# Wider weight strips and separate rail blocks in the last feed-forward, single loads in layer 0, and a split of the retention copies

**Profiler page.** The page is one execution under the profiler, slowest core; times in us unless marked ns, Lnnn a source line. Parts: engine busy times, 40 slices in busy tenths (PEclk is TensorE's granted clock), DMA queues, the critical chain, the costliest instruction groups (busy, mean ns, idle before and its releaser), DMA issues. The chain is left out here.

```text
span 10526.9 us, 92040 instructions; the slowest of 8 cores (10451.1 to 10526.9 us)
## 1 busy us (share of the span) xinstructions
PE 7201.6 (68%) x25254; PEld 2602.1 (25%) x25254; DVE 2399.9 (23%) x3952; ACT 2269.7 (22%) x3847; POOL 1119.4 (11%) x1176
## 2 busy tenths in 40 slices
PE   4888856758888577615778988946664366666664
PEld 1222212222222122202333433412221122222221
DVE  2221221122222301131111111120102133333333
ACT  3222230133322310221111211211111311111111
POOL 2000010020000100130011211220001200000002
PEclk9666678876666688857889999967776578888886
DMA  2110001110001011101112112111011011111110
GB/s 81 17 17 15 15 13 21 22 22 17 11 17 19 8 23 21 16 32 22 23 27 43 25 31 43 25 36 31 16 24 46 5 25 17 17 18 18 17 17 34
DMA packets 108780, 249.56 MB, mean 24 GB/s; under 512 B 13632, under 2 KB 49120, under 8 KB 104416
## 3 DMA queue, kind: packets, MB, share of 16 engines
q0 software_dynamic: 99584, 190.01, 11.1%
q1 hardware_dynamic: 8720, 53.68, 1.4%
HBM read 407.91 MB, written 25.72 MB: 41 GB/s over the span
## 5 line engine op out<-in xcount | busy, mean ns | idle before, releaser
L549 PE MATMUL pb<-A,WR 128*128 128x512 bf16 x5120 | 1379.7, 424 | 745.5 <-DMA WR<-ffn 181.2
L1588 DVE TENSOR_TENSOR SX<-SX,pb 128x512 f32<-128x512 f32 x1024 | 704.5, 688 | 1353.5 <-PE pb L1580 1351.9
L549 PEld LDWEIGHTS pb<-A,WR 128*128 128x128 bf16 x5120 | 533.8, 106 | 1592.8 <-issue 1170.5
L1580 PE MATMUL pb<-A,WR 128*128 128x512 bf16 x2048 | 630.3, 452 | 299.0 <-DMA WR<-wcT 219.2
L1580 PE MATMUL pb<-A,PP 128*128 128x512 bf16 x2048 | 623.7, 448 | 301.2 <-DMA PP<-wcT 221.2
L937 PE MATMUL pb<-MB,PP 128*64 128x512 bf16 x1280 | 751.9, 624 | 19.0 <-DVE MB L973 19.0
L952 PE MATMUL pb<-PP 64*128 64x512 bf16 x1280 | 705.0, 585 | 26.9 <-ACT MB L967 13.0
L1061 PE MATMUL pb<-A,WR 128*128 128x512 bf16 x2048 | 521.4, 422 | 197.7 <-DMA WR<-ffn 197.7
L1542 ACT ACTIVATE A<-pb 128x512 bf16<-128x512 f32 x512 | 305.7, 597 | 1569.0 <-PE pb L1534 1566.8
L1431 PE MATMUL pb<-A,WR 128*128 128x512 bf16 x2048 | 495.7, 408 | 157.6 <-DMA WR<-fc 157.6
L973 DVE TENSOR_TENSOR MB<-pb,PF 128x512 bf16<-128x512 f32 x512 | 354.3, 692 | 890.7 <-PE pb L937 843.0
(11 more groups left out here) (163 smaller groups left out, 6242.5 us busy)
## 6 DMA issues: line engine op xcount, KB each, us to landing
A<-fc POOLq DMA_DIRECT2D x8, 4096.0 KB, 22.5
WR<-w POOLq DMA_DIRECT2D x36, 512.0 KB, 5.3
WR<-ffn POOLq DMA_DIRECT2D x32, 512.0 KB, 5.3
WR<-ffn POOLq DMA_DIRECT2D x64, 256.0 KB, 4.1
A<-xpark SPq DMA_DIRECT2D x4, 4096.0 KB
WR<-fc POOLq DMA_DIRECT2D x32, 512.0 KB, 5.3
WR<-wcT POOLq DMA_DIRECT2D x64, 256.0 KB, 4.0
PP<-wcT POOLq DMA_DIRECT2D x64, 256.0 KB, 4.0
```

What stands on the lines that cost most here:

```text
L549: st=(kt == 0), sp=(kt == Kt - 1): e.matmul(bank[:, 0:512], sl[:, kt * 128:kt * 128 + 128], rhs, start=st, stop=sp),
L1580: sp=(ci == 3): e.matmul(bank[:, 0:512], sl[:, ci * 128:ci * 128 + 128], self.A2[:, half * 8192 + ci * 2048 + nb * 512: half * 8192 + ci * ...
L1588: e.tensor_add(self.SX[:, dt * T + nb * 512:dt * T + nb * 512 + 512], self.SX[:, dt * T + nb * 512:dt * T + nb * 512 + 512], bank[:, 0:512 ...
```

**Starting point.**

| what | before |
|---|---|
| time, median of 5 runs | 11064.1 us (10803.88 to 11106.82) |
| the profiled execution's own time | 10528.43 us |
| its span, slowest core (core 2) | 10526.9 us |
| TensorE matmuls busy | 7201.6 us (68%) |
| VectorE, ScalarE busy | 2399.9 us (23%), 2269.7 us (22%) |
| mean granted TensorE clock, core 2 | 0.767 |
| landing of a `wcT` load of 256 KB, median | 4.0 us |
| landing of an `ffn` load of 512 KB, median | 5.3 us |
| 2,048 matmuls 128x512 of L1372 with no idle time before them | 452.5 us |

**Task.**

```python
# layer 0, attention block: two inner layers of retention and a feed-forward
scores = jnp.einsum('bhld,bhmd->bhlm', q, k) * D[None]   # D: causal decay
ret = jnp.einsum('bhlm,bhmd->bhld', scores, v)
...
h = jax.nn.gelu(h @ ffn1_w[i] + ffn1_b[i], approximate=False) @ ffn2_w[i] + ffn2_b[i]
...
# layer 1, feed-forward block ("rails": 64 groups of 16 features, 4 heads)
y = jnp.einsum('btri,hrij->bthrj', xr, rail_maker)
z = jnp.einsum('bthrj,hrkj->bthrk', y, rail_up_proj)
h = jax.nn.gelu(z.reshape(b, t, -1), approximate=False)  # 16384 features
out = h @ w_cproj.T                                      # back to 1024
```

**Patch.**

1. `proj` pairs its loads only where it goes over all tiles (`mt_range` is None). The calls for `ffn1`, with a range of 8 tiles, now load each strip by itself.
2. In the retention, every second copy below the diagonal is made by VectorE and no longer by ScalarE.
3. In the last feed-forward the chunks go in 16 groups of 8. A strip is 8 blocks wide, 8 matmuls accumulate in PSUM, the ring has 12 slots of twice the size, and the rail matmuls and Gelus of a group all stand ahead of its main matmuls, with 4 PSUM banks in turn and the whole of `A2` as their target.

```diff
@@ -226,7 +226,7 @@
     h["upT"] = np.ascontiguousarray(
         inputs["L1_ffn_rail_up_proj"].transpose(3, 0, 1, 2))
     wct = np.ascontiguousarray(inputs["L1_ffn_w_cproj"].T)
-    wct = wct.reshape(32, 4, 128, 8, 128).transpose(0, 3, 2, 1, 4)
+    wct = wct.reshape(16, 8, 128, 8, 128).transpose(0, 3, 2, 1, 4)
     h["wcT"] = np.ascontiguousarray(wct)
     return h
 
@@ -502,7 +502,7 @@
         banks = banks or self.pb[0:4]
         s_w = b.sem(wsem)
         dtok = [None] * (len(mts) if mt_range is not None else Mt)
-        pair_ok = (nslot % 2 == 0 and len(mts) > 1)
+        pair_ok = (mt_range is None and nslot % 2 == 0)
 
         def issue_dma(i):
             if pair_ok:
@@ -962,12 +962,18 @@
                         st = sT[i % LK]
                         stg = self.bank_guard(st, ("sTm", i % LK))
                         off = mc - 4 * nb
-                        if off < 0:
+                        if off < 0 and i % 2 == 0:
                             b.emit("scalar", lambda e, sb=sb, st=st:
                                    e.activation(st, sb[:, 0:512], AF.Copy),
                                    wait=(mmt,) + stg)
                             self.bank_done(sb, self.s_act.tok())
                             evtok[i] = self.s_act.tok()
+                        elif off < 0:
+                            b.emit("vector", lambda e, sb=sb, st=st:
+                                   e.tensor_copy(st, sb[:, 0:512]),
+                                   wait=(mmt,) + stg)
+                            self.bank_done(sb, self.s_dve.tok())
+                            evtok[i] = self.s_dve.tok()
                         else:
                             b.emit("vector", lambda e, sb=sb, st=st, off=off:
                                    e.tensor_mul(
@@ -1496,91 +1502,73 @@
                 b.dma("sync", dst, mcv[:, :, :, a, par, :])
         b.wait("sync", (b.sem("dma_sync").tok(),))
         b.block()
-        wc = b.inp("wcT", (32, FT, 128, 4, 128))
+        wc = b.inp("wcT", (16, FT, 128, 8, 128))
         s_w = b.sem("s_wld")
-        NCS = 16
-        csl = [self.WR[:, i * 512:(i + 1) * 512] for i in range(8)] + \
-            [self.PP[:, i * 512:(i + 1) * 512] for i in range(8)]
-
-        def issue_c(gi):
-            if gi % 2 == 1:
-                return
-            sidx = gi % NCS
-            w = (self.bank_guard(None, ("cs", sidx))
-                 + self.bank_guard(None, ("cs", sidx + 1)))
-            if sidx < 8:
-                dst = self.WR[:, sidx * 512:(sidx + 2) * 512]
-            else:
-                dst = self.PP[:, (sidx - 8) * 512:(sidx - 6) * 512]
-            b.dma("gpsimd",
-                  dst.rearrange("p (t kt m) -> p t kt m", t=2, kt=4),
-                  wc.ap()[gi // FT, gi % FT:gi % FT + 2].rearrange(
-                      "t p kt m -> p t kt m"),
-                  wait=w, sem=s_w)
-
-        for gi in range(NCS):
-            issue_c(gi)
-        self._cnxt = NCS
-        h_done = [None] * 33
-        rail_q = []
-
-        def rail_item(cg, ci, nb, first):
-            c = cg * 4 + ci
-            pt_x = (c % 32) // 4
-            half = cg % 2
-            bk = self.pb[4 + (ci * NB + nb) % 2]
-            w0 = self.ln_done if (cg == 0 and ci == 0 and nb == 0) else ()
-            b.emit("tensor", lambda e, c=c, nb=nb, bk=bk, pt_x=pt_x:
-                   e.matmul(
-                bk[:, 0:512], self.A3[:, c * 128:c * 128 + 128],
-                self.A1[:, pt_x * T + nb * 512:pt_x * T + nb * 512 + 512],
-                start=True, stop=True),
-                wait=w0 + self.bank_guard(bk), inc=((self.s_pe, 1),))
-            ptk = self.s_pe.tok()
-            a2g = self.bank_guard(None, ("A2h", half)) if first else ()
-            b.emit("scalar", lambda e, ci=ci, nb=nb, bk=bk, half=half:
-                   e.activation(
-                self.A2[:, half * 8192 + ci * 2048 + nb * 512:
-                        half * 8192 + ci * 2048 + nb * 512 + 512],
-                bk[:, 0:512], AF.Gelu), wait=(ptk,) + a2g)
-            self.bank_done(bk, self.s_act.tok())
-
-        def queue_rail(cg):
-            first = True
-            for ci in range(4):
+        csl = [self.WR[:, i * 1024:(i + 1) * 1024] for i in range(4)] + \
+            [self.PP[:, i * 1024:(i + 1) * 1024] for i in range(8)]
+        NCS = len(csl)
+        for cg in range(16):
+            mc_guard = self.bank_guard(None, "A2h")
+            for ci in range(8):
+                c = cg * 8 + ci
+                pt_x = (c % 32) // 4
                 for nb in range(NB):
-                    rail_q.append((cg, ci, nb, first))
-                    first = False
-
-        def flush_rail(n):
-            for _ in range(min(n, len(rail_q))):
-                rail_item(*rail_q.pop(0))
-
-        queue_rail(0)
-        flush_rail(99)
-        h_done[0] = self.s_act.tok()
-        for cg in range(32):
-            if cg + 1 < 32:
-                queue_rail(cg + 1)
-            half = cg % 2
+                    bk = self.pb[2 + (ci * NB + nb) % 4]
+                    w0 = self.ln_done if (cg == 0 and ci == 0 and nb == 0) \
+                        else ()
+                    b.emit("tensor", lambda e, c=c, nb=nb, bk=bk, pt_x=pt_x:
+                           e.matmul(
+                        bk[:, 0:512], self.A3[:, c * 128:c * 128 + 128],
+                        self.A1[:, pt_x * T + nb * 512:pt_x * T + nb * 512 + 512],
+                        start=True, stop=True),
+                        wait=w0 + self.bank_guard(bk),
+                        inc=((self.s_pe, 1),))
+                    ptk = self.s_pe.tok()
+                    b.emit("scalar", lambda e, ci=ci, nb=nb, bk=bk:
+                           e.activation(
+                        self.A2[:, ci * 2048 + nb * 512:
+                                ci * 2048 + nb * 512 + 512],
+                        bk[:, 0:512], AF.Gelu),
+                        wait=(ptk,) + (mc_guard if ci == 0 and nb == 0
+                                       else ()))
+                    self.bank_done(bk, self.s_act.tok())
+            h_done = self.s_act.tok()
+            def issue_c(gi, cg=cg, s_w=s_w, wc=wc, csl=csl):
+                if gi % 2 == 1:
+                    return
+                sidx = gi % NCS
+                w = (self.bank_guard(None, ("cs", sidx))
+                     + self.bank_guard(None, ("cs", sidx + 1)))
+                if sidx < 4:
+                    dst = self.WR[:, sidx * 1024:(sidx + 2) * 1024]
+                else:
+                    dst = self.PP[:, (sidx - 4) * 1024:(sidx - 2) * 1024]
+                b.dma("gpsimd",
+                      dst.rearrange("p (t kt m) -> p t kt m", t=2, kt=8),
+                      wc.ap()[gi // FT, gi % FT:gi % FT + 2].rearrange(
+                          "t p kt m -> p t kt m"),
+                      wait=w, sem=s_w)
+
+            if cg == 0:
+                for gi in range(NCS):
+                    issue_c(gi)
+                self._cnxt = NCS
             for dt in range(FT):
                 gi = cg * FT + dt
                 sl = csl[gi % NCS]
                 wtk = s_w.tok()
                 for nb in range(NB):
                     bank = self.pb[(dt * NB + nb) % 2]
-                    for ci in range(4):
+                    for ci in range(8):
                         wt = ()
                         if ci == 0:
-                            wt = (wtk,) + self.bank_guard(bank)
-                            if dt == 0 and nb == 0:
-                                wt += (h_done[cg],)
+                            wt = (wtk, h_done) + self.bank_guard(bank)
                         b.emit("tensor", lambda e, ci=ci, nb=nb, sl=sl,
-                               bank=bank, half=half, st=(ci == 0),
-                               sp=(ci == 3): e.matmul(
+                               bank=bank, st=(ci == 0), sp=(ci == 7):
+                               e.matmul(
                             bank[:, 0:512], sl[:, ci * 128:ci * 128 + 128],
-                            self.A2[:, half * 8192 + ci * 2048 + nb * 512:
-                                    half * 8192 + ci * 2048 + nb * 512 + 512],
+                            self.A2[:, ci * 2048 + nb * 512:
+                                    ci * 2048 + nb * 512 + 512],
                             start=st, stop=sp), wait=wt,
                             inc=((self.s_pe, 1),))
                     ptk = self.s_pe.tok()
@@ -1590,15 +1578,11 @@
                         self.SX[:, dt * T + nb * 512:dt * T + nb * 512 + 512],
                         bank[:, 0:512]), wait=(ptk,))
                     self.bank_done(bank, self.s_dve.tok())
-                    flush_rail(1)
                 self.bank_done(None, self.s_pe.tok(), ("cs", gi % NCS))
-                while self._cnxt < 32 * FT and self._cnxt <= gi + NCS - 1:
+                while self._cnxt < 16 * FT and self._cnxt <= gi + NCS - 1:
                     issue_c(self._cnxt)
```

(5 more changed lines are left out.)

**Estimate beforehand.** TensorE was taken to bound the last feed-forward: matmuls 905, waits 440, clock 61, rail blocks 434 make 1,840 us against 2,113, 273 less. With 45 more in layer 0, net 228 below 11,064.1 us: forecast 10,830, range 10,500 to 11,010.

**Effect.** Faster: a run takes 2.5% less time than it did.

The changed kernel took 10,456.95 us in the median of 6 runs (10,252.93 to 10,705.35), the kernel before 10,972.82 us in the median of 10 (10,516.91 to 11,186.83). The ratio so found is 0.9747, 95% interval 0.9705 to 0.9789: 2.5% faster (the quotient of the two medians, 0.953, is not that comparison). Applied to the 11,064.1 us from which the forecast started, it gives 10,784 us.

A forecast was written before the change was run, and what follows sets the result against it.

The forecast's parts named there:

- Waits: Last feed-forward: 120 weight waits of 4.9 us become 44 exposed of about 6.2, 14 more lying under separate rail blocks.
- Clock loss: Last feed-forward before: 461 us of TensorE's busy time, 3.8 per wait, put down to a lower granted clock after waits.
- forecast saving of 273: Last feed-forward: TensorE's 2,113 us before falls to 1,840 after, so 273 us less.
- Halving VectorE's additions: Last feed-forward: half as many additions on VectorE would pay nothing.
- Rail blocks: Last feed-forward: ScalarE paces each separate block, 32 x 0.80 us plus filling, 27 us each, 434 in all.
- Single loads in layer 0: First feed-forward of layer 0 loses paired loads; more waits and slower matmuls cost about 45 us more.
- Retention copies: Retention: ScalarE waits 0.50 us for TensorE per item, so moving half its copies to VectorE gives nothing.
- forecast net of 228 us: Whole kernel: 273 us saved in the last feed-forward, less about 45 lost in layer 0.
- The strongest way to be slower: Last feed-forward: low clock lasts through the chunk after rail blocks; stage 2,517 us, kernel about 11,510; slower had chance 0.06.

**Why the prediction was right, and which terms were off.**

The forecast was 10,830 us, 2.1% below the 11,064 us from which it started; measured were 2.5%.

**Main cause, shown.** The kernel is 2.5% faster because the last feed-forward stalls less often for weights. A strip's first matmul waits for the count of all loads issued so far, and so for the one issued a moment ago. With twice as wide strips there are 44 exposed waits of 6.2 us (273 us) where there were 121 of 4.9 (587 us), and less time is lost at the lower clock behind them (128 us where it was 266). Three runs show that it is the waits. With four narrow strips to a load, everything else unchanged, the stage fell from 2,043 to 1,721 us; with each wide strip loaded by itself the changed kernel's stage rose from 1,811 to 2,137; and with a semaphore for each pair of slots, so that a strip waits for its own load, the old stage fell to 1,200, with no wait for weights left. The rival, that half as many VectorE additions bring the gain, is refuted as the main cause: the old stage gained 322 us with all 1,024 additions kept, and the changed one lost 326 with 512. A smaller part is theirs, as the ledger shows.

**The ledger of the stage.** An undisturbed matmul takes 0.216 us, 995 us for 4,608. Before, 995 + 587 of waits leaves 339 of the 1,921 us. Counted matmul by matmul on one core, 266 of them were lost at the lower clock (granted clock 0.50, matmul records of over 0.45 us, where one at the higher clock has 0.38), 2.2 per wait, and 43 at the higher clock, where the first matmul of an accumulation waited for VectorE to empty its PSUM bank. After: 885 for the 4,096 main matmuls + 273 of waits + 394 for the rail blocks leaves 141 of 1,693; 128 were lost at the lower clock, 2.1 for each of 44 waits and 16 rail blocks, and under 1 to VectorE. So 314 us came from waits, about 138 from the clock, about 43 from VectorE's additions, and 111 from moving the 512 rail matmuls out of the main sequence; 394 went back to the separate rail blocks. That is 212 of the 228 us net, and 16 stay unassigned. The parts of the clock and of VectorE are read from the traces; no run changes either by itself.

**Waits (44 of 6.2 us instead of about 120 of 4.9): right.** Count and length came out as forecast, 273 us. So did the claim that the 14 loads issued at the end of a group land under the rail block.

**Clock loss (461 us before, 3.8 per wait): mis-sized.** I added the busy times of three groups, 630.3 + 623.7 + 225.3 = 1,479, and took what exceeded the bare pace for clock loss. But neighbouring matmuls of different groups overlap: the window shows 1,318 us of TensorE busy. The stage before was thus set at 2,113 us where the stretch was 1,921, and 3.8 us per wait was about 2.2. That made both sides of the difference too long. The old side also held 30 us of idle time ahead of the stage's first matmul, which stayed and which the new side left out. So the forecast saving of 273 was too large; it was 232.

**Halving VectorE's additions (nothing): mis-sized.** It was worth about 43 us: so much TensorE waited for VectorE at the higher clock before, and under 1 us after.

**Rail blocks (27 us each, 434 in all, at ScalarE's pace of 0.80 us): a little too dear.** They took 24.4 to 26.1 us, 394 in all. In the block a matmul starts every 0.74 us, not every 0.80 as ScalarE's copies did in the retention.

**Single loads in layer 0 (45 us more): wrong.** The feed-forward stages took 746.8 and 746.2 us, before 745.8 and 747.5. The waits for loads grew (89.1 to 104.3 us in one stage), but they fall on the moment when TensorE also waits for ScalarE to empty the PSUM banks, and that wait shrank from 46.4 to 26.8. I had priced the new waits as if nothing ran under them. That the two waits overlap is read from these sums; no run takes them apart.

**Retention copies (nothing): wrong by 31 us.** "ScalarE waits 0.50 us for TensorE per item" was read where TensorE ran at its lower clock, one item per 1.10 us. Where it ran at the higher one, ScalarE set the pace at 0.80 us; with the copies split an item starts every 0.65 us there, and more items run at that clock (104 and not 29 in the first block of one core). The two retention blocks took 22 and 9 us less; the 22 came again with the copies split and the old last feed-forward kept (1,174 us for the first block, 1,196 before), while the 9 are less than the spread between cores (1,180 to 1,201 us before).

The overstated saving in the last stage (41 us) and the two errors in layer 0 (45 and 31) partly cancel: the forecast net of 228 us stands against about 267. That the total came so near is in part luck; the count and the length of the waits, on which the gain rests, were right by their reasons.

**The strongest way to be slower did not happen.** It was that the low clock of a rail block lasts through the chunk behind it, with 0.442 us for each main matmul; behind a rail block 64 of them took 16.01 us, 0.25 each.

**What to carry to other kernels.**

When an engine waits on the running count of a load queue, look at which load the count includes: a deep ring of early loads is worth nothing if the wait names the newest one. Price a wait by what runs under it, and read the pace of a pipeline at each clock level that it sees. Busy times of groups that are issued alternately overlap (here 1,479 us in sum and 1,318 in the window), so a stage's length is taken from its window and not from their sum.

**What the runs showed that I had not expected.**

- With its own semaphore for each pair of slots the stage went from 2,043 to 1,200 us, 3.6 times the gain of the change. The Trainium skill, page "DMA: Bandwidth & Descriptors", section "Why a DMA increments its semaphore by 16 and not by 1", asks for one semaphore per slot in flight, because the counts of two loads in flight mix. The time seen here is a second reason for the same rule; the stale data of which the page warns is shown by no run here.
- With the waits for weights gone, VectorE set the pace in the strips without rail matmuls: with 4 matmuls to an addition 64 matmuls took 15.8 us there, where 64 at 0.216 us are 13.8. The deeper accumulation of the changed kernel, which the forecast priced at nothing, removes that; the two together were not run.
- The landing of a load depended on its size and on how it was cut: one wide strip of 256 KB landed in 3.6 to 3.7 us in the median of a core, two of them in one load of 512 KB in 5.1 to 5.3, two narrow strips of 128 KB each in 4.0 to 4.3, four of them (512 KB) in 5.5 to 5.7. Twice the size cost about 1.6 us, some 40%, so fewer and larger loads cut the sum of the waits though each one is longer.
